# The mask rows in memory: pitch 16,640 bytes in place of 16,384

**Profile.** How to read it: one execution, slowest core, us unless ns; L and a number is a source line. 1 busy time by engine, 2 the same in 40 slices (tenths; PEclk the granted TensorE clock), 3 DMA queues, 4 the chain that set the end, 5 groups by cost and what they waited for, 6 DMA issues and landing times. The chain is left out here.

```text
span 848.9 us, 22049 instructions; the slowest of 8 cores (842.7 to 848.9 us)
## 1 busy us (share of the span) xinstructions
PE 645.9 (76%) x9606; PEld 627.2 (74%) x9606; DVE 680.7 (80%) x918; ACT 722.0 (85%) x853; POOL 104.1 (12%) x171
## 2 busy tenths in 40 slices
PE   0579877785998589885877859875896758778894
PEld 0478877784988589885877849875896758778894
DVE  2589878967898788967889589977798677979876
ACT  0499999879787979879998999879997599889864
POOL 4331000100101010110101001010010100020102
PEclk9999999998999989998999879999999889989997
DMA  9999999999999999999999999999999999999900
GB/s 144 84 86 86 86 86 87 86 88 84 79 85 86 88 85 86 87 87 86 85 86 86 87 86 86 86 87 85 86 88 85 85 86 87 86 86 88 84 8 16
DMA packets 19253, 71.04 MB, mean 84 GB/s; under 512 B 2128, under 2 KB 2512, under 8 KB 19024
## 3 DMA queue, kind: packets, MB, share of 16 engines
q0 software_dynamic: 18432, 67.12, 94.9%
q1 hardware_dynamic: 576, 2.36, 1.1%
q10 hardware_dynamic: 144, 0.10, 0.0%
HBM read 270.63 MB, written 0.26 MB: 319 GB/s over the span
## 5 line engine op out<-in xcount | busy, mean ns | idle before, releaser
L901 PE MATMUL acc<-G,a 128*128 128x130 f16 x7776 | 519.2, 229 | 109.5 <-DVE a L1218 105.7
L901 PEld LDWEIGHTS acc<-G,a 128*128 128x128 fp8e4 x7776 | 499.9, 102 | 120.2 <-DVE a L1218 107.2
L639 ACT ACTIVATE a<-srow,bigd 128x1024 uint8<-128x1024 f32 x448 | 475.2, 1137 | 24.8 <-PE acc L901 24.6
L1210 DVE TENSOR_TENSOR a<-ring,a 128x1024 uint32<-128x1024 uint32 x98 | 119.8, 1222 | 90.2 <-ACT a L639 73.9
L473 POOL DMA_DIRECT2D ring<-adj x105 | 56.7, 540 | 610.8 <-DVE a L1218 600.6
L1200 DVE TENSOR_TENSOR entries<-entries,ring 128x1024 uint32<-128x1024 uint32 x99 | 120.7, 1219 | 0.0
L1218 DVE TENSOR_TENSOR a<-ring,a 128x1024 uint32<-128x1024 uint32 x98 | 119.5, 1219 | 0.0
L947 PE MATMUL S<-late 128*128 128x130 f16 x384 | 50.3, 220 | 20.1 <-issue 20.1
L674 ACT ACTIVATE late<-srow,bigd 128x1024 uint8<-128x1024 f32 x56 | 59.5, 1135 | 0.0
L947 PEld LDWEIGHTS S<-late 128*128 128x128 fp8e4 x384 | 37.7, 98 | 21.2 <-issue 21.2
L947 PE MATMUL S<-late,kept 128*128 128x130 f16 x384 | 50.5, 222 | 0.0
(11 more groups left out here) (191 smaller groups left out, 661.5 us busy)
## 6 DMA issues: line engine op xcount, KB each, us to landing
ring<-adj POOLq DMA_DIRECT2D x105, 512.0 KB, 23.0
kept<-adj POOLq DMA_DIRECT2D x18, 512.0 KB, 53.2
late<-adj POOLq DMA_DIRECT2D x5, 512.0 KB, 92.9
xs<-x SPq DMA_DIRECT2D x1, 1792.0 KB, 15.4
xs<-x SPq DMA_DIRECT2D x1, 256.0 KB, 3.4
out<-ex SPq DMA_DIRECT2D x2, 128.0 KB, 2.7
wp<-weights ACTq DMA_DIRECT2D x1, 98.0 KB, 3.6
```

The costliest lines, as they stand in the source:

```text
L639: r = nc.scalar.activation(to[:, b], srow_of(0, g)[:, 0:rows], ACT.Relu, bias=bigd[0][:, blocks * l + b:blocks * l + b + 1], scale=BIG)
L901: r = nc.tensor.matmul(chunk(g, k), tile[:, n, b * P:(b + 1) * P].bitcast(FP8), G0[:, near_blocks * l + n, c].rearrange("p t e -> p (t e)" ...
L1210: tts(u32(to), u32(tile), u32(to), ALU.bitwise_and).then_inc(a1_ready, 1)
```

**Starting point.**

| what | before |
|---|---|
| time, median of 3 (lowest to highest) | 854.06 us (853.06 to 856.65) |
| span of the profiled core | 848.9 us |
| spans of the 8 cores | 842.7 to 848.9 us |
| DVE busy | 680.7 us (80%) |
| ACT busy | 722.0 us (85%) |
| PE busy | 645.9 us (76%) |
| mask loads (queue q0), share of the 16 DMA engines | 94.9% |

**Computes.**

```python
h = maximum(layernorm(x), 0)
Wh = h @ W                                   # (8192, 64); W.T in layer 1
e = leaky_relu((Wh @ a1)[:, None] + (Wh @ a2)[None, :], 0.2)
scores = where(adj > 0, e, -9e15)
x = x + elu(softmax(scores, axis=1) @ Wh)
```

**Modification.** Each 16 KB row of a mask tensor is followed by 64 unused int32 (256 bytes), in both halves of every tensor. Rows so begin 16,640 bytes apart. The tensors have shape (2, 128, 4160) in place of two contiguous halves, and the kernel takes the first 4096 entries of each row; the number of loads, the bytes that each reads, their order and their destinations are those of before.

```diff
+GAP = 64
 def program(nc, shapes):
-    adj = [[d[_PIECE.format(i, j)] for j in range(CORES)] for i in range(CORES)]
+    rows = [[d[_PIECE.format(i, j)][:, :, 0:TILE] for j in range(CORES)] for i in range(CORES)]
+    adj = [[r if i == CORES - 1 else r.rearrange("h p (b i) -> h p b i", i=IG) for r in row] for i, row in enumerate(rows)]
...
-    pieces = [[np.ascontiguousarray(b.reshape(own, HALVES, LB, P).transpose(1, 3, 2, 0)) for b in row] for row in blocks]
+    def rows_apart(halves):
+        to = np.zeros((HALVES, P, TILE + GAP), np.int32)
+        for half, rows_of_half in zip(to, halves):
+            half[:, 0:TILE] = rows_of_half.reshape(P, TILE)
+        return to
+
+    pieces = [[rows_apart(b.reshape(own, HALVES, LB, P).transpose(1, 3, 2, 0)) for b in row] for row in blocks]
...
-            m[_PIECE.format(CORES - 1, j)] = np.stack([h.reshape(P, -1) for h in halves])
+            m[_PIECE.format(CORES - 1, j)] = rows_apart(halves)
```

**Predicted.** The prediction took the mask transfers to bound the kernel: 780 us of streaming, 39 us behind it and some 30 us of start and last jobs, all unchanged. It forecast 853 us, range 838 to 864.

**Effect.** Run time stayed within half a per cent, down by 0.32%.

The changed kernel takes 850.69 us (849.50 to 852.63, 19 runs), the kernel before 854.00 us (850.16 to 856.93, 19 runs) on the same chip. The ratio is 0.9968, 95% interval 0.9956 to 0.9979: 0.3% faster, small but clear of the noise. (The ratios in this document are estimated from all the runs and are not the quotient of the two medians, which would be 0.9961 here; at effects this small the two differ by up to 0.1%.) The second fact in these numbers is as telling as the medians: the range of times shrank from 6.8 us to 3.1 us, and the quickest runs differ by only 0.7 us.

The account below looks back on a forecast made before the run.

Parts of the forecast that it names:

- the rate that it kept fixed: Rate of reading the mask rows, 344 GB/s for a core, expected to stay; one per cent is worth 7.8 us.
- The sum: Whole kernel: 780 us of streaming, 39 us behind it with DMA idle, some 30 us of start and last jobs; none changes.
- 780 us of streaming: Mask transfers: 67.12 MB written at 86 GB/s, expected not to change.
- 39 us behind it: Stretch after the streaming in which the DMA is idle, 39 us, expected not to change.
- start and last jobs: Remaining term of the kernel's time, some 30 us, expected not to change.
- way to slower: Mask rows off 16 KB multiples may each touch one more 256-byte piece: 1.6% of 780 us, 12 us more, 866 us.
- way to faster: Mask reads: shifting rows evens out 16 engines reading in step; a 2% higher rate takes off 15 us, to 839 us.

**Why the prediction was right or wrong.**

The change lays the 16 KB rows of the mask 256 bytes further apart and thereby makes each mask tensor 64 KB longer. The prediction was 853 us in a range of 838 to 864, most likely no change beyond 0.5%; measured were 850.69 us against 854.00 us, ratio 0.9968 (0.9956 to 0.9979).

The forecast held in its number, but not because its reasoning did: the rate that it kept fixed moved, by so little that the result stayed inside a range 26 us wide.

The main cause of the 0.3%: the transfers themselves, in the core that gets its data last. With all computation left out and only the 128 mask loads run, the time fell from 799.76 to 795.62 us, and 98% of the chain that ended last were transfers; the mean of the eight cores' spans went from 794.0 to 792.1 us, and the slowest core's lead over it from 3.6 to 1.6 us. The gain has two parts, which come together only in the time of the slowest core. For the whole kernel on one chip, the mean of the eight cores' spans went from 845.3 to 843.8 us, and the slowest core's lead over that mean from 3.5 to 2.0 us: 1.4 us from a slightly quicker mean core, 1.5 us from a more even share, 2.9 us in all. The second part comes mostly with the length of the tensors: with rows left at 16,384 bytes and only 64 KB added to each tensor, the slowest core fell by 1.4 us (848.8 to 847.4), 1.0 us of it in its lead over the mean. The first comes mostly with the distance of the rows, 1.0 of its 1.4 us; the other 0.4 us, with the length alone, are within the noise.

Point by point:

- That the transfers bound the kernel was right. In the profile before they fill the DMA engines at 85 to 86 GB/s written between 200 and 600 us, and on the slowest core the last load lands 34.8 us before the end in both kernels. The loads alone gained 4.1 us on one chip, the whole kernel 3.3 and 2.9 us on two others.
- That no byte, packet, wait or engine's work would move was right: 18,432 packets and 67.12 MB in both, and the waits of VectorE for loads (16.1 and 14.3 us) and for ScalarE (81.8 and 80.2 us) stayed.
- The sum has 780 us of streaming, 39 us behind it and some 30 us of start and last jobs. That is 849 us, the span of the profiled core, and the forecast of 853 us isn't what it adds up to: it is the time of before less 1 us. The stretch behind the last load is 34.8 us, as the 39 us begin at 810 us, before it lands at 814.1 us. The range, 838 to 864 us, leaves out the prediction's own way to slower, 866 us.
- The step that failed is "I see no row that shows this rate held down by the spacing, so I expect it to stay". The rate didn't quite stay. It wasn't steady in every stretch either, as was said there: the profile before has a slice of 79 GB/s, from 212 to 233 us. The reasoning took the rate of the profiled core in whole GB/s, and 1 GB/s is 1.2% of 86, so that no such row could have shown 0.3%. It also took one core for the chip: the time is that of the slowest of eight cores, and these end 7.5 us apart on average though they read equally much. The spans of the eight cores, 842.7 to 848.9 us, were in the profile before, and their unevenness wasn't made a term of the sum.
- The way to faster named there, that shifting the rows evens out the reads, had the direction right and the size wrong: it was priced at 2% of the streaming or 15 us, and the loads alone gave 0.5% or 4.1 us, of which the mean core's rate makes 2.0 us. What was evened out is in part another thing than it said: when the cores end, and that mostly by the tensors' length. That the 16 engines had read in step, no run shows.
- The way to slower, one more piece of 256 bytes for each row or 12 us, did not occur. With the loads alone the trace has a mean packet of 773 ns over all cores with rows 16,640 bytes apart and of 774 ns with 16,384, where one piece in 64 would have added 12 ns. By the Trainium skill, page "DMA: Bandwidth & Descriptors", section "How a descriptor splits into AXI transactions", a transfer that doesn't begin on a 256 byte boundary is read from the boundary below, which in its example of 576 bytes makes four transactions in place of three. 16,640 is 65 times 256, so that every row of a tensor that begins on such a boundary still begins on one, and the trace agrees with no extra cost.
- The same page, section "Latency and other measured facts", tells of a rate that falls by half when rows lie 4 or 8 MB apart, that 4 KB more restored it, and 192 bytes did not. Here the power of two was 16 KB, and no such fall was there to be removed: the loads alone read 338 GB/s before and 339 GB/s after. Doubling the distance to 32,768 bytes gave 847.41 us against 847.70 us, no loss.
- The Trainium skill's page "HBM Reference", section "Specifications", gives about 358 GB/s for a core whose neighbour reads too. The 338 GB/s of the loads alone, over their whole span, lie 6% under it, so that it didn't rule out a gain of some per cent; with the change they read 339 GB/s.

What stays open is why the length of the tensors makes the cores more even, and why rows 256 bytes further apart make the mean core quicker. One trait of the first is on record: the spans of neighbouring cores (0 and 1, 2 and 3, and so on) rise and fall together in the kernel before, with a mean correlation of 0.39 over 46 runs, and no longer do in the 55 runs of kernels with tensors 64 KB longer, -0.02. So in the whole kernel the delay that went is mostly one that neighbours share, not one core's gain at its neighbour's cost; the loads alone don't show that tie. That places in memory are shared out differently among the cores' streams would fit, but no run here looked at where in memory a tensor lies or let fewer cores read, and the argument is not shown. The part of the row distance rests on one comparison beside the longer tensors on one chip, and on loads compared across two. Whether 256 bytes are the best distance wasn't tried.

**What to carry to other kernels.**

- Where the loads bound all cores, as here, the time is that of the core whose loads end last. Look at the spans of all cores in all runs, at their mean and at the slowest one's lead over it, before a rate read from one core is used: here 7.5 us lay between cores that read equally much, and the layout took away a third of it.
- A changed layout moves two things, the distance of rows and the size and place of whole tensors. Undo one of them before crediting the other: here tensors longer by 64 KB, with no row moved, gave about half of the gain (1.4 of 2.9 us on the slowest core).
- For effects of a few tenths of a per cent, leave out the computation and time the transfers alone, and compare on one chip only: the chips differed by 0.7% in the kernel before.

**What the runs showed of the hardware that was not expected.**

- Eight cores that only read, each 268 MB, end 7.5 us apart on average (790.1 to 797.6 us), and which core is last changes from run to run. With rows 16,640 bytes apart it is 3.7 us.
- With the mean core's span unchanged as far as five runs each show (796.1 and 796.0 us for the loads alone), the length of the tensors alone changed how far apart the cores end, from 6.6 to 3.5 us.
- Neighbouring cores are late together with tensors of exactly 4 MB (correlation of their spans 0.39, 46 runs) and of 8 MB (0.44, 12 runs, rows 32,768 bytes apart), and not with tensors 64 KB longer than 4 MB (-0.02, 55 runs). This is for the whole kernel; the loads alone, with 11 runs, don't show it (-0.21).
- The loads alone need 799.8 us, the whole kernel on the same chip 847.7 us. It adds 48 us, of which most comes behind the last load: 34.8 us in the profile of the kernel before (taken on another chip), 3.7 us in that of the loads alone.
